# A graph network's third pass: seven dense groups and one gathered, trailing by twenty batches, with one multiply for the three weighted parts

### What does this kernel compute?

```python
h = _graph_conv(feat, W1, b1, src, dst, out_norm, in_norm, n)   # pass 1
h = jax.nn.relu(h)
h = _graph_conv(h, W2, b2, src, dst, out_norm, in_norm, n)      # pass 2
msg = h[src] * eweight
return jax.ops.segment_sum(msg, dst, num_segments=n)            # pass 3
```

### Which lines change?

Seven groups are dense and one is gathered (`VN` is 90 and `VT` 3; the ring has 15 slots). VectorE runs five dense steps first; each of 30 further rounds then makes the one-hots of one gathered step and of the dense step five later, and TensorE takes the gathered chunks 20 batches behind. The three multiplies of a batch by the parts of the weight become one, over a layout in which the three parts of a pair of columns lie together; the splitting of the weights writes that layout.

```diff
--- before.py
+++ after.py
@@ -97,15 +97,17 @@
     IXEND = [QLAST[0] + 1, QLAST[1] + 1, QLAST[2] + 1, BLC]
     RING = BLC
 
-    ND = 6
+    ND = 7
     VD = ND * GD
     V0 = VD // P * BLC + min(n for n in range(BLC) if RANGE[n] + RD > VD % P)
     VN = (NT - 1) * BLC + LASTC - V0
     VB = VD // P
-    VRING = 20
+    VRING = 15
     DSTEPS = ND * GB // 4
-    VT = -(-VN // DSTEPS)
-    assert V0 + DSTEPS * VT <= RSLOTS and VN >= (DSTEPS - 2) * VT
+    VLAG = 5
+    VSTEPS = DSTEPS - VLAG
+    VT = -(-VN // VSTEPS)
+    assert V0 + VSTEPS * VT <= RSLOTS and VN >= (VSTEPS - 2) * VT
     VBASE = [(V0 + n) // BLC * P + RANGE[(V0 + n) % BLC] - VD for n in range(VN)]
     VLAST = [max(n for n in range(VN) if VBASE[n] // GD <= k) for k in range(NG - ND)]
     VFIRST = [min(n for n in range(VN) if (VBASE[n] + RD - 1) // GD >= k) for k in range(NG - ND)]
@@ -295,7 +297,7 @@
 
 
         w_lo = oh_half[:, 0:2 * BW * P].rearrange("p (a g j c) -> p a g j c", a=2, j=P, c=2)
-        w_dh = oh_half[:, 2 * BW * P:2 * BW * (P + 3 * WC)].rearrange("p (a k g j c) -> p a k g j c", a=2, k=3, j=WC, c=2)
+        w_dh = oh_half[:, 2 * BW * P:2 * BW * (P + 3 * WC)].rearrange("p (a g k j c) -> p a g k j c", a=2, k=3, j=WC, c=2)
         w_eq = sb("w_eq", [P, 2, WC * BW], BF16).rearrange("p a (g j c) -> p a g j c", j=WC, c=2)
 
         h3_words = H3.rearrange("p t f -> p (t f)").bitcast(F32)
@@ -307,7 +309,7 @@
         v_ix = h3_words[:, v_end - 2 * VRING:v_end].bitcast(I32)
 
         WN = ND * GB * BW
-        w_part = h3_words[:, v_end:v_end + 3 * WN // 2].bitcast(BF16).rearrange("p (k c) -> p k c", k=3)
+        w_part = h3_words[:, v_end:v_end + 3 * WN // 2].bitcast(BF16).rearrange("p (g k c) -> p g k c", k=3, c=2)
 
         bank = [ctx.enter_context(nc.psum_tensor(f"bank{i}", [P, 512], F32))[:, :] for i in range(8)]
 
@@ -850,16 +852,16 @@
             def onehots_weighted(b, k):
 
                 c0 = b * (4 * BW) + k * BW
+                g0 = b * (2 * BW) + k * (BW // 2)
                 dve.wait_ge(s_built, b * 4 + (NBATCH + 4 + k - 1))
                 dve.wait_ge(s_oh, b * 4 + (NBATCH + k - 1))
                 v.tensor_tensor(w_eq[:, k % 2], iotas(P, BW // 2, 1, WC), pairs(keyB[:, ds(c0, BW)], WC),
                                 ALU.is_equal).then_inc(s_weq, 1)
                 v.tensor_tensor(w_lo[:, k % 2], iotas(P, BW // 2, 0, P), pairs(loB[:, ds(c0, BW)], P), ALU.is_equal)
                 dve.wait_ge(s_weq, b * 4 + (k + 1))
-                for part in range(3):
-                    last = v.tensor_tensor(w_dh[:, k % 2, part], w_eq[:, k % 2],
-                                           pairs(w_part[:, part, ds(c0, BW)], WC), ALU.mult)
-                last.then_inc(s_oh, 1)
+                shape = [P, BW // 2, 3, WC, 2]
+                v.tensor_tensor(w_dh[:, k % 2], w_eq[:, k % 2].unsqueeze(2).to_broadcast(shape),
+                                w_part[:, ds(g0, BW // 2)].unsqueeze(3).to_broadcast(shape), ALU.mult).then_inc(s_oh, 1)
 
             def general_onehots(n, q):
 
@@ -924,13 +926,13 @@
                 dve.wait_ge(s_built, NBATCH + 4)
                 dve.wait_ge(s_wr, 1)
                 dve.wait_ge(s_pdv, 2 * NT)
-                rest = ew1C[:, 0:WN]
+                rest = ew1C[:, 0:WN].rearrange("p (g c) -> p g c", c=2)
                 for k in range(2):
-                    v.tensor_copy(w_part[:, k, :], rest).then_inc(s_wpart, 1)
+                    v.tensor_copy(w_part[:, :, k, :], rest).then_inc(s_wpart, 1)
                     dve.wait_ge(s_wpart, 2 * k + 1)
-                    v.tensor_tensor(rest, rest, w_part[:, k, :], ALU.subtract).then_inc(s_wpart, 1)
+                    v.tensor_tensor(rest, rest, w_part[:, :, k, :], ALU.subtract).then_inc(s_wpart, 1)
                     dve.wait_ge(s_wpart, 2 * k + 2)
-                v.tensor_copy(w_part[:, 2, :], rest).then_inc(v_ready, 1)
+                v.tensor_copy(w_part[:, :, 2, :], rest).then_inc(v_ready, 1)
                 dve.wait_ge(v_ready, 1)
 
                 def gathered_onehots(b, half):
@@ -942,16 +944,17 @@
                     v.tensor_tensor(v_oh[:, half], v_eq, ew1R[:, ds(b * VT + (V0 - VB * BLC), VT)].unsqueeze(
                         1).to_broadcast([P, RD, VT]), ALU.mult).then_inc(v_ohs, 1)
 
-                def step(b, half):
-                    gathered_onehots(b, half)
+                def dense_step(b):
                     for k in range(4):
                         onehots_weighted(b, k)
 
-                with dve.Fori(0, DSTEPS // 2) as i:
+                for b in range(VLAG):
+                    dense_step(b)
+                with dve.Fori(0, VSTEPS // 2) as i:
                     for half in range(2):
-                        step(i * 2 + half, half)
-                if DSTEPS % 2:
-                    step(DSTEPS - 1, 0)
+                        gathered_onehots(i * 2 + half, half)
+                        dense_step(i * 2 + (half + VLAG))
+                assert VSTEPS % 2 == 0
 
             for q in range(3):
                 with dve.If(fast == 1):
@@ -1273,7 +1276,7 @@
                                 normed(((0, 1), (2, 3), (4,))[j])
 
                             for k in range(NG - ND - 1):
-                                if q == 2 and g * (GB // 4) + j == VLAST[k] // VT + 1:
+                                if q == 2 and g * (GB // 4) + j == VLAST[k] // VT + 1 + VLAG:
                                     take_gathered(k)
                         if g > 0:
                             take_agg(q, g - 1)
@@ -1446,7 +1449,7 @@
                                        start=True, stop=True)
                     else:
                         for part in range(3):
-                            mm = t_.matmul(to, w_lo[:, i % 2, w // 2, :, w % 2], w_dh[:, i % 2, part, w // 2, :, w % 2],
+                            mm = t_.matmul(to, w_lo[:, i % 2, w // 2, :, w % 2], w_dh[:, i % 2, w // 2, part, :, w % 2],
                                            start=(part == 0), stop=(part == 2))
                 mm.then_inc(s_built, 1)
 
@@ -1582,8 +1585,8 @@
                                 for hi in range(NT * max(i - 1, 0) // (GB - 1), NT * i // (GB - 1)):
                                     apply(q, g - 1, hi)
                             if q == 2:
-                                batch = g * GB + i
-                                for n in range(VT * batch // 4, min(VT * (batch + 1) // 4, VN)):
+                                batch = g * GB + i - 4 * VLAG
+                                for n in range(max(VT * batch // 4, 0), min(VT * (batch + 1) // 4, VN)):
                                     gathered(n)
                 with pe.Else():
                     general_pass(q, q)
```

### Where does the old version spend its time?

One profiled execution on the slowest core, in us unless ns is written; L12 is line 12 of the kernel. 1 busy time (PEld: TensorE's weight loads), 2 busy tenths in 40 slices (PEclk: granted clock), 3 DMA queues, 4 the chain that ended last, 5 costly groups with the idle time before them and its releaser, 6 DMA issues.

```text
span 1903.7 us, 42935 instructions
## 1 busy us (share of the span) xinstructions
PE 1502.9 (79%) x16187; PEld 1113.9 (59%) x16187; DVE 1170.6 (61%) x3773; ACT 360.7 (19%) x830; POOL 1123.2 (59%) x1087
## 2 busy tenths in 40 slices
PE   3746998995888899668777888778887888878886
PEld 3633665554866677436555666556665666656654
DVE  7989995205898888534554555555555455554554
ACT  7164555000222222310010000000001000000000
POOL 1500000782777774057777777777777777777772
PEclk9977999997599999767888888887788788887887
DMA  4302200311111111023222222332222222222221
GB/s 118 99 1 95 123 2 15 152 65 50 48 47 48 47 49 28 27 82 81 79 78 79 80 78 80 80 80 80 79 79 78 80 78 80 80 79 80 80 78 35
DMA packets 65418, 133.03 MB, mean 70 GB/s; under 512 B 19891, under 2 KB 45478, under 8 KB 64055
## 3 DMA queue, kind: packets, MB, share of 16 engines
q0 software_dynamic: 47280, 99.19, 19.4%
q1 hardware_dynamic: 18052, 32.56, 4.9%
HBM read 114.44 MB, written 17.24 MB: 69 GB/s over the span
## 4 chain that ended last, share of the span: by engine, by line
PE 32%; POOL 24%; DVE 17%; issue 15%; DMA 8%; ACT 2%; DVEq 1%; POOLq 0%; SPq 0%; ACTq 0%
POOL arena L570 17%; PE bank L1640 9%; POOL H L549 7%; PE bank L1472 6%; DMA arena<-table_scratch,arena 6%; DVE oh_words L846 4%; DVE arena L1055 3%; PE bank L1660 3%; PE bank L1643 2%; PE bank L1645 2%; PE bank L1449 2%; PE bank L1476 2%; DMA H<-table_scratch,H 1%; DVE arena L698 1%; PE bank L1489 1%
## 5 line engine op out<-in xcount | busy, mean ns | idle before, releaser
L570 POOL DMA_INDIRECT arena<-table_scratch,arena x831 | 798.6, 961 | 335.0 <-issue 232.0
L1640 PE MATMUL bank<-arena 128*128 128x256 bf16 (+15 forms) x3369 | 589.7, 282 | 58.7 <-DMA arena<-table_scratch,arena 58.4
L1643 PE MATMUL bank<-arena 128*128 128x48 bf16 x2493 | 506.5, 225 | 0.0
L1640 PEld LDWEIGHTS bank<-arena 128*128 128x128 bf16 x3369 | 313.3, 110 | 141.0 <-DMA arena<-table_scratch,arena 68.2
L1030 DVE TENSOR_TENSOR arena<-arena 128x80 bf16<-128x80 bf16 (+1 forms) x342 | 86.6, 294 | 385.2 <-PE bank L1645 381.9
L1643 PEld LDWEIGHTS bank<-arena 128*128 128x128 bf16 x2493 | 278.2, 112 | 1.3
L549 POOL DMA_INDIRECT H<-table_scratch,H x196 | 211.8, 1081 | 64.9 <-issue 54.0
L1472 PE MATMUL bank<-arena,H 128*128 128x400 bf16 x1200 | 229.4, 337 | 3.0 <-DVE H L383 3.0
L1330 ACT COPY arena<-bank 128x512 f32<-128x512 f32 x98 | 59.0, 602 | 879.3 <-PE bank L1645 879.3
L1034 DVE TENSOR_SCALAR arena<-iota_h,arena 128x256 bf16<-128x256 int16 x831 | 181.5, 295 | 0.0
L1645 PE MATMUL bank<-arena 128*16 128x16 bf16 x831 | 157.1, 189 | 0.0
(11 more groups left out here) (248 smaller groups left out, 1877.1 us busy)
## 6 DMA issues: line engine op xcount, KB each, us to landing
arena<-table_scratch,arena POOLq DMA_INDIRECT x831
spill_scratch<-arena SPq DMA_DIRECT2D x4, 2500.0 KB, 7.8
arena<-spill_scratch SPq DMA_DIRECT2D x4, 2500.0 KB, 9.6
H<-table_scratch,H POOLq DMA_INDIRECT x196
table_scratch<-H SPq DMA_DIRECT2D x5, 480.0 KB, 2.9
table_scratch<-H SPq DMA_DIRECT2D x1, 1600.0 KB, 7.1
out_dram<-arena SPq DMA_DIRECT2D x24, 64.0 KB
edge_scratch<-arena SPq DMA_DIRECT2D x1, 1160.2 KB
```

The lines of the kernel that those rows point to most:

```text
L570: g.indirect_dma_start(ring[:, n, :], None, table3, bass.IndirectOffsetOnAxis(ap=idxs[:, n:n + 1], axis=0)).then_inc(landed[n // RJ], 16)
L1640: t_.matmul(bank[q % 2][:, (a0 - q * QD) * R:(a1 - q * QD) * R], row, seg[:, (a0 - d0) * R:(a1 - d0) * R], start=False, stop=False, skip_g ...
L1643: t_.matmul(bank[2][:, 0:3 * P].rearrange("p (k d) -> p k d", d=P)[:, :, d0:d0 + RD], row, tim, start=False, stop=False, skip_group_check= ...
```

### How fast was the old version?

| | us |
|---|---|
| median of 3 runs | 1897.6 (1897.08 to 1899.52) |
| profiled execution, its own time | 1905.75 |
| span of its profile | 1903.7 |
| table of rows to DRAM, its transfer | 450.5 to 457.6 |
| first weighted multiply of the third pass (VectorE) | starts at 458.2 |
| first product with a whole group | starts at 519.1 |
| last batch's matmuls | 771.6 to 772.5 |
| last copy of a group's sums (ScalarE) | 782.2 |
| two one-hot operations of a gathered step (VectorE) | 0.36 and 0.28 each |

### What was predicted before the run?

VectorE, unhindered by gathers, was to set the third pass's pace: 39, 216, 40 and 9 us sum to 304 us against 314, roughly 10 us gained. The forecast was 1887 us, between 1872 and 1904 us.

### Faster or slower?

The kernel needs nearly the same time, 0.41% less.

The changed kernel takes 1889.74 us (median of 5 runs, 1888.90 to 1890.76); the kernel before took 1897.08 us (5 runs, 1894.91 to 1899.52). The ratio is 0.9959, 95% interval 0.9947 to 0.9971: 7 to 8 us faster.

What follows compares the result with a forecast made beforehand.

Steps and rivals of the forecast that it cites:

- The gathers bind before: Third pass before the change: GpSimd's 196 gathers take 277 us of a 314 us pass, and VectorE loses 39.1 us waiting.
- They stop binding, at about 128 us for 90: Third pass: gathers cut from 196 to 90 take about 128 us at the same pace and no longer bind.
- The fused multiply takes 0.85 us start to start, a batch 1.93 us: VectorE, third pass: one 1500-element multiply takes 0.85 us against 1.01 us for three; a batch takes about 1.93 us.
- 20 batches without gathered work, 39 us: Start of the third pass: 20 batches without gathered work take 39 us.
- 106 batches at 1.93 plus 0.11 us: Middle of the third pass: 106 batches at 1.93 us plus 0.11 us for gathered one-hots take 216 us.
- The last 14 at 2.85 us, 2.64 before: End of the third pass: 14 batches bound by TensorE's quarter products, about 2.85 us each against 2.64 before, 40 us.
- 9 us for stalls and the slow clock: Third pass: 9 us added for stalls and for the half-speed clock early in the pass.
- The strided splitting of the weights takes back about 1 us: Splitting of the weights: its strided writes cost about 1 us of the gain.
- Nothing after the pass should move: After the third pass: no change in time expected.
- The two ways to the other side: Slower outcomes, chance 0.15: fused multiply takes 1.6 us, kernel near 1965 us; or TensorE's clock halves, near 1900 us.

### Why was the prediction right, and which terms were off?

The main cause of the gain: GpSimd's gathers set the pace of the third pass before, at 2.50 us a batch, and the change takes them off the path by cutting them from 196 to 90, so that a batch costs what VectorE needs, 2.10 us. That pays for 20 more batches only because the three multiplies became one, which takes a batch on VectorE from 2.05 to 2.08 us down to 1.92: with the three multiplies kept, the rest of the change took 1903.18 us, 4 us more than the kernel before beside it. The kernel went from 1897.08 to 1889.74 us, ratio 0.9959 (0.9947 to 0.9971). The forecast was 1887 us, and about 10 us gained.

- **"The gathers bind before": shown.** With three of every five gathers left out of the kernel before, and all other work kept, it took 1872.65 us beside 1902.55, ratio 0.9845. TensorE's waits for gathered rows, 39.3 us in the pass before, are none after the change.
- **"They stop binding, at about 128 us for 90": the conclusion held, the pace did not.** The forecast kept 1.42 us from one gather to the next. In the changed kernel's first batches it is 1.91 us, one gather in each of VectorE's batches, with 1.61 us of busy time for each; over the whole pass the mean busy time is 1.44 us, where it was 1.08. The 90 gathers had room for that; the 196 had not. This interaction was not seen ahead.
- **"The fused multiply takes 0.85 us start to start, a batch 1.93 us": held.** The trace has 0.85 and 1.92.
- **"20 batches without gathered work, 39 us": held.** From VectorE's first one-hot at 455.6 us to ScalarE's copy of the 20th batch at 495.5 us it is 39.9 us, the last build and copy among them.
- **"106 batches at 1.93 plus 0.11 us": the second term was too small.** The rate is 2.10 us from the 20th to the 100th batch. The gathered one-hots cost 0.68 to 0.79 us a step of four batches, 0.17 to 0.20 us a batch, where the forecast put 0.44 a step: they shrank from 112 to 48 elements, but only from 0.36 and 0.28 us to 0.20 and 0.23, and from the start of the first to the start of the next batch more passes than the two take. From the copy of the 20th batch to that of the 126th it is 223.3 us, where the sum had 216: 7 us too few.
- **"The last 14 at 2.85 us, 2.64 before": the sum held, its basis did not.** They took 40.4 us (718.8 to 759.2), 2.88 us each, where the sum had 40. But 2.64 us was the shortest distance between two builds, not the pace: the last 14 before took 2.92 us each (731.7 to 772.6), with gathered products among the first of them too. They were forecast to become slower and did not.
- **"9 us for stalls and the slow clock": hardly needed for that.** The clock rose about 20 us sooner than before, and VectorE waited 13.8 us in all, 9.0 of them inside the last 14 batches. The term was taken up by the 7 us that the gathered one-hots were short. That the pass was summed to 304 us and took 303.6 (455.6 to 759.2) is in so far luck: two wrong terms cancel.
- **"The strided splitting of the weights takes back about 1 us": the size held, the reason did not.** Its five operations took 5.2 us before and 5.9 after (0.78 and 1.41 us each became 0.89 and 1.62), about in proportion to the seventh group, 1400 elements for 1200. With six groups and the same strides, in the kernel before with the one multiply alone, they took 0.79 and 1.41 us: the strides cost nothing that shows.
- **"Nothing after the pass should move": as far as profiles show.** In the profiles of eight variants of this kernel, the rest of the span is 1116.7 to 1122.9 us, in no order of their times. The pass ends 13.2 us sooner in the two profiles, while the medians differ by 7.3; the profiled execution of before was 9 us above its median, and where in it those 9 us lie stays open. The 314 us that the forecast subtracted from were read from that same profile, so the 10 us that it gained on paper were measured from a slow base; the medians moved by 7.3 us, and the forecast of 1887 us was 2.7 us too low.
- **The two ways to the other side did not come.** The one multiply did not slow to 1.6 us but kept the pace of its parts, and TensorE's idle time did not bring its clock to half speed: it stayed at 1.00 from 530 to 770 us.

The parts alone would have misled. The one multiply alone made the kernel 21 us slower (1919.76 us beside 1898.79, ratio 1.0107), although it shortened VectorE's work: a gather's busy time went from 1081 to 1182 ns, 196 of them with the gaps between from 277 to 296 us, and they were what bound. The same edit in the kernel with few gathers gained 12.8 us (1859.86 against 1872.65), which rules out the new layout and TensorE as the cause of that loss. Seven dense groups alone cost 9 us (1908.04, ratio 1.0044), since 140 batches at 2.22 us (311 us) are longer than 120 at 2.50 (300 us). Seven dense groups and the one multiply together, without the lag, gained (1893.28, ratio 0.9964). The lag of five steps is the small part: 4.9 us with three multiplies (1908.04 to 1903.18 us, timed side by side). With the one multiply the ratios, 0.9964 without and 0.9959 with it, don't tell the two apart, and the profile has the pass end 3.5 us sooner. It spares an 8.6 us slower start, and part of that is given back later, above all in the last 30 batches, 3.1 us, where the gathered one-hots and products of the last five steps then fall.

That VectorE's instructions slow the gathers is shown twice: by overlap in one and the same kernel, 0.94 us while VectorE waits and up to 1.72 us under its unbroken work, and by the one multiply alone, which changed nothing on GpSimd and took its gathers from 1081 to 1182 ns. The Trainium skill, page "SBUF — State Buffer", section "Who interferes with whom", says that a VectorE instruction with two inputs in SBUF contends with a GpSimd instruction that reads SBUF. All of VectorE's instructions in these batches have two such inputs, and the gathers take their row numbers from SBUF; the trace agrees in that the gathers slow down, with these numbers; that it is the reading of the row numbers that is held up, no run here shows. The same section also tells of a probe in which `tensor_tensor` did not stall DMA; the gathers here are slowed beside `tensor_tensor` alone, and the measurement decides.

### What carries over to other kernels?

When two streams share a pass, find out which one binds by thinning out one of them: leaving out three of every five gathers gave 30 us at once, and so showed that they bound. Shortening the stream that doesn't bind can cost time, if the freed engine then gets in the way of the one that does; cut the binding stream first, and the same edit pays. When work is moved from a gather to a dense form, count the pace of each on its own, and take tail distances as a mean over several batches, not the shortest.

### What did the runs show of the hardware?

A gather by GpSimd depends strongly on what VectorE does. Its busy time is 0.94 us while VectorE waits, 1.08 on average in the kernel before, and 1.61 beside the back-to-back batches at the start of the changed kernel's pass, where it falls into step with them. From the start of the changed kernel's pass, two gathers, with the multiply and the next `w_eq` that start between them:

```profile
463.63 1.61 POOL L551 DMA_INDIRECT H<-table_scratch,H  x1 [0.30 <-issue]
464.34 0.93 DVE L863 TENSOR_TENSOR oh_words<-w_eq,H 128x1500 bf16<-128x1500 bf16 x1
...
465.19 0.41 DVE L858 TENSOR_TENSOR w_eq<-iota,keyB 128x500 bf16<-128x500 bf16 x1
...
465.54 1.61 POOL L551 DMA_INDIRECT H<-table_scratch,H  x1 [0.30 <-issue]
```

From 463.63 to 465.54 is 1.91 us, VectorE's batch; the first gather ends at 465.24, as the next `w_eq` starts at 465.19. Beside back-to-back batches of three multiplies, with seven dense groups and the lag, one gather took 37.5 us. It is not alone: in four of the kernels, three with the three multiplies and one with the one multiply and few gathers, 29 gathers of this pass took over 2.2 us, 19 of them between 4.5 and 7. All 29 ended 1.0 to 1.2 us after the start of the first one-hot operation of a gathered step. So a gather can be held through whole batches, and each time it ended with VectorE's short break from dense batches. Why some gathers are held like this and others pass once a batch was not tried.

A `tensor_tensor` on bf16 over five groups, three parts, 50 columns and a pair, with an input repeated along each of two different axes, ran at the pace of the smaller ones: 932 ns for 1500 elements, beside 412 for 500 and 818 for 1280, about 0.52 ns an element and 0.15 us of fixed time.
